# Two buffers for the normed rows of an attention and expert layer, and a new order of scatters, norms and of the expert tail

### What is the reference?

```python
x = x + attention(layernorm(x))          # x [8, 512, 128]; 16 heads of 64; rmsnorm and rope on q and k
x2d = layernorm(x).reshape(4096, 128)
vals, idx = top_k(x2d @ router_w.T + router_b, 2)           # 16 experts
gates = softmax(vals)
pos = running count of tokens of the chosen expert          # in order of tokens
kept = pos < capacity                                       # capacity 640; gates renormed over the kept ones
packed[expert, pos] = x2d[token]                            # 16 x 640 rows
h = gelu(packed @ w1 + b1)                                  # 128 -> 512
y = h @ w2 + b2                                             # 512 -> 128
x = x + sum over the two choices of gate * y[expert, pos]
```

### What does the change do?

`xn2` gets a second buffer, chosen by the batch's parity, and its row numbers advance by 2T in each. The second norm's rows are computed by VectorE in stage 0, behind the projection, and no more by ScalarE in stage 1; the first norm of batch b + 2 moves from stages 1 to 3 into stage 0 too. GpSimd sends one scatter a step in stages 4 to 7, behind the rstd operations, and the other four in the next batch's stage 0; for the last batch but one it sends 1, 1, 3 and 3. `count_places` moves ahead of the peaks of stage 3. In the experts the output tiles are handed on in parts of 2 and 3 (4 and 1 before), the transposes for expert 1 stand behind the first chunk of expert 0, and the last two experts' matmuls are reordered. The final loads are issued together, ahead of all stores, in code written out in full.

```diff
-        xn2 = sb("xn2", [P, TOPK, TPB, ROW])
+        xn2 = sb("xn2", [P, 2, TOPK, TPB, ROW])
...
+PART = 2
+LAST_SENT = (0, 1, 2, 5, 8)
...
 # gpsimd
+                def send(b, items):
+                    if 0 in items:
+                        pool.wait_ge(s_fill, 16 * fills)
+                        pool.wait_ge(s_at, b + 1)
+                        pool.wait_ge(s_rows, b + 1)
+                    for item in items:
+                        scatter_row(nc, packed, xn2[:, b % 2], scatter_at, s_scat, item // TOPK, item % TOPK)
-                    if step.norm(2):
-                        ln_rstd(0, b + 2)
-                    if any(step.at(4 + i) for i in range(TPB)):
-                        scatter_row(nc, packed, xn2, scatter_at, s_scat, step.stage - 4, 0)
...                     # rot addition
+                    if step.norm(0):
+                        ln_rstd(0, b + 2)
+                    if step.at(0):
+                        if b > 0:
+                            send(b - 1, range(4, 8))
+                        ln_rstd(1, b)
...                     # ssv and rstd
-                    if step.at(0):
-                        ln_rstd(1, b)
-                    if any(step.at(4 + i) for i in range(TPB)):
-                        scatter_row(nc, packed, xn2, scatter_at, s_scat, step.stage - 4, 1)
+                    for i in range(TPB):
+                        if step.at(4 + i):
+                            send(b, range(LAST_SENT[i], LAST_SENT[i + 1]) if b == B - 2 else range(i, i + 1))
...
 # vector
+                def ln_apply(w, b, to):
+                    dve.wait_ge(s_lnb[w], b + 1)
+                    for i in range(TPB):
+                        last = v.tensor_scalar(to[:, i, 0:C], row(b, i), lnr[:, w, i:i + 1], lnb[:, w, i:i + 1],
+                                               ALU.mult, ALU.add)
+                    last.then_inc(s_lnx[w], 1)
+                def ln2_apply(b):
+                    wait(dve, s_scat, 16 * TPB * TOPK * (b - 1))
+                    ln_apply(1, b, xn2[:, b % 2, 0])
...                 # place_tokens
                     dve.wait_ge(s_goal, b + 1)
+                    wait(dve, s_scat, 16 * TPB * TOPK * b)
...                 # the steps
+                    if step.at(3):
+                        count_places(b)
                     peaks(1)
+                    if step.norm(0):
+                        dve.wait_ge(s_x, b * 16 + 16 * 3)
+                        ln_stats(0, b + 2)
+                        if b >= 0:
+                            ln1_apply(b + 2)
                     if step.at(0):
                         project_out(b, bank_o[:, :])
+                        dve.wait_ge(s_x2, b + 1)
+                        ln_stats(1, b)
...
-                    if step.at(3):
-                        count_places(b)
                     peaks(2)
...                     # ss
                     if step.at(0):
-                        dve.wait_ge(s_x2, b + 1)
-                        ln_stats(1, b)
+                        ln2_apply(b)
...
-                    if step.norm(1):
-                        dve.wait_ge(s_x, b * 16 + 16 * 3)
-                        ln_stats(0, b + 2)
 # scalar
                     projected(2)
-                    if step.at(1):
-                        ln2_apply(b)
...
-                    if step.norm(3):
-                        act.wait_ge(s_lnT[0], b + 2)
-                        ln_apply(0, b + 2, xn)
 # experts: gpsimd
-                    pool.wait_ge(s_ye, e * 2 + 3)
-                    settle(pool, s_mark)
                     for j in range(SJ):
+                        if j in (0, PART):
+                            pool.wait_ge(s_ye, e * 2 + (2 if j == 0 else 3))
+                            settle(pool, s_mark)
 # experts: tensor
                 slots_in(0, 0)
-                hidden(0, 0, range(FC))
+                hidden(0, 0, (0,))
                 slots_in(1, 1)
+                hidden(0, 0, range(1, FC))
...
                 hidden(E - 1, 1, (0, 1))
-                outputs(E - 2, 0, (0, 1))
+                outputs(E - 2, 0, range(SJ))
                 hidden(E - 1, 1, (2, 3))
-                outputs(E - 2, 0, range(2, SJ))
                 outputs(E - 1, 1, range(SJ))
 # experts: sync
-                for par in range(2):
-                    load_rows(par, par)
-                with sp.Fori(0, B // 2 - 1) as k:
...
+                for b in range(B):
+                    for k in range(TOPK):
+                        sp.dma_start(tiles_of(rows[k], b), results_view[:, k, b]).then_inc(s_back[b], 16)
+                for b in range(B):
+                    sp.wait_ge(s_res, b + 1)
+                    sp.dma_start(out_tiles[:, b], tiles_of(rows[0], b)).then_inc(s_out, 16)
```

More of the change, by code:

```diff
@@ L397, in _ @@
                 g.memset(empty[:, :, C:ROW], NOWHERE).then_inc(s_empty, 1)
-                g.iota(xn2[:, :, :, C:ROW], pattern=[[TOKENS, TOPK], [P, TPB], [0, 1]], base=-T, channel_multiplier=1,
-                       allow_small_or_imprecise_dtypes=True)
+                for par in range(2):
+                    g.iota(xn2[:, par, :, :, C:ROW], pattern=[[TOKENS, TOPK], [P, TPB], [0, 1]], base=(par - 2) * T,
+                           channel_multiplier=1, allow_small_or_imprecise_dtypes=True)
                 g.iota(iota[:, :, :], pattern=[[0, TPB], [1, E]], base=0, channel_multiplier=0,
                        allow_small_or_imprecise_dtypes=True).then_inc(s_const, 1)
-                for step in attention_steps():
-                    n, b = step.number, step.batch
-                    if step.norm(2):
-                        ln_rstd(0, b + 2)
-                    if step.at(4):
+                def send(b, items):
+                    if 0 in items:
                         pool.wait_ge(s_fill, 16 * fills)
@@ L411, in _ @@
                         pool.wait_ge(s_rows, b + 1)
-                    if any(step.at(4 + i) for i in range(TPB)):
-                        scatter_row(nc, packed, xn2, scatter_at, s_scat, step.stage - 4, 0)
+                    for item in items:
+                        scatter_row(nc, packed, xn2[:, b % 2], scatter_at, s_scat, item // TOPK, item % TOPK)
+                for step in attention_steps():
+                    n, b = step.number, step.batch
                     if has_unit(step, 1):
@@ L456, in next_rows, with ln1_apply @@
                 def next_rows(b):
-                    wait(dve, s_scat, 16 * TPB * TOPK * b)
-                    v.tensor_scalar(xn2[:, :, :, C:ROW], xn2[:, :, :, C:ROW], float(T), None, ALU.add).then_inc(s_goal, 1)
+                    goals = xn2[:, b % 2, :, :, C:ROW]
+                    v.tensor_scalar(goals, goals, float(2 * T), None, ALU.add).then_inc(s_goal, 1)
+                def ln_apply(w, b, to):
[4 more added lines that the diff above has]
+                    last.then_inc(s_lnx[w], 1)
+                def ln1_apply(b):
+                    dve.wait_ge(s_lnT[0], b)
+                    ln_apply(0, b, xn)
+                def ln2_apply(b):
+                    wait(dve, s_scat, 16 * TPB * TOPK * (b - 1))
+                    ln_apply(1, b, xn2[:, b % 2, 0])
                 def row(b, i):
@@ L465, in _ @@
                 ln_stats(0, 0)
+                ln_apply(0, 0, xn)
                 def split_weights(p):
@@ L624, in _ @@
                     if step.at(0):
-                        dve.wait_ge(s_x2, b + 1)
-                        ln_stats(1, b)
+                        ln2_apply(b)
+                    if step.norm(0) and b < 0:
+                        ln1_apply(b + 2)
                     if step.at(1):
                         next_rows(b)
-                    if step.norm(1):
-                        dve.wait_ge(s_x, b * 16 + 16 * 3)
-                        ln_stats(0, b + 2)
                     if step.at(2):
@@ L653, in _ @@
                 next_rows(B - 1)
+                ln2_apply(B - 1)
                 add_router_bias(B - 1)
@@ L662, in _ @@
                 a = nc.scalar
[L664 to L675, removed]
                 def copy_rows(b):
                     act.wait_ge(s_lnx[1], b + 1)
-                    a.activation(xn2[:, 1, :, 0:C], xn2[:, 0, :, 0:C], ACT.Copy).then_inc(s_rows, 1)
+                    a.activation(xn2[:, b % 2, 1, :, 0:C], xn2[:, b % 2, 0, :, 0:C], ACT.Copy).then_inc(s_rows, 1)
                 def normed_out(b):
@@ L685, in normed_out @@
                     a.activation(xnT_hi[:, :], bank_m[:, :], ACT.Copy).then_inc(s_xnT, 1)
-                ln_apply(0, 0, xn)
                 act.wait_ge(s_wqkv, 16)
@@ L770, in _ @@
                         copy_rows(b)
-                    if step.norm(3):
-                        act.wait_ge(s_lnT[0], b + 2)
-                        ln_apply(0, b + 2, xn)
                     qk_out(1)
                     exp_tile(3)
-                ln2_apply(B - 1)
                 copy_rows(B - 1)
@@ L947, in _ @@
                     if step.at(1):
```

(44 more changed lines are left out.)

### What did one profiled run look like?

How to read it: one execution, slowest core, us unless ns; L and a number is a source line. 1 busy time by engine, 2 the same in 40 slices (tenths; PEclk the granted TensorE clock), 3 DMA queues, 4 the chain that set the end, 5 groups by cost and what they waited for, 6 DMA issues and landing times. The chain is left out here.

```text
span 1109.3 us, 19907 instructions
## 1 busy us (share of the span) xinstructions
PE 970.5 (87%) x6464; PEld 684.1 (62%) x6464; DVE 768.2 (69%) x2107; ACT 717.9 (65%) x1802; POOL 715.4 (64%) x549
## 2 busy tenths in 40 slices
PE   2879999999999999999999999999998618999960
PEld 2545676657566666666676667656765417898950
DVE  4668878886888798779778886887787214443425
ACT  4558868886887688778768886887676114343413
POOL 4747657796788578857968796689568031555560
PEclk8789999999999999999999999999999958999985
DMA  4940000010011000000100000001001011433317
GB/s 153 324 127 21 30 20 21 25 32 23 20 33 37 21 20 29 31 20 24 39 28 20 25 31 25 21 28 40 19 23 34 20 44 51 115 116 114 122 43 227
DMA packets 68375, 60.83 MB, mean 55 GB/s; under 512 B 11143, under 2 KB 54446, under 8 KB 68032
## 3 DMA queue, kind: packets, MB, share of 16 engines
q1 hardware_dynamic: 63680, 52.12, 15.2%
q0 software_dynamic: 4608, 7.62, 2.0%
HBM read 40.26 MB, written 21.31 MB: 56 GB/s over the span
## 5 line engine op out<-in xcount | busy, mean ns | idle before, releaser
L585 DVE CUSTOM_DVE_ANT_0 bank_s<-bank_s,hidden 128x128 f32<-128x128 f32 (+3 forms) x512 | 237.0, 509 | 108.9 <-PE bank_s L834 108.8
L706 ACT ACTIVATE prob<-bank_s,negm 128x128 f32<-128x128 f32 (+3 forms) x512 | 263.3, 523 | 11.6 <-DVE negm L585 11.6
L436 POOL TENSOR_TENSOR swp<-sc,sinw 128x512 f32<-128x512 f32 x128 | 164.0, 1302 | 79.3 <-DVE sc L645 79.1
L834 PE MATMUL bank_s<-qkT 64*128 64x128 f32 (+3 forms) x1024 | 209.1, 485 | 0.0
L875 PE MATMUL bank_t<-ident,prob 128*128 128x128 f32 x1280 | 189.0, 278 | 5.6 <-DVE probT L564 5.6
L425 POOL TENSOR_TENSOR rstd<-ssv,half 128x16 f32<-128x16 f32 x64 | 186.6, 2916 | 5.0
L729 ACT ACTIVATE raw<-bank_m 128x384 f32<-128x384 f32 x248 | 121.4, 489 | 97.2 <-PE bank_m L856 97.1
L418 POOL TENSOR_TENSOR rot<-rot,swp 128x1024 f32<-128x1024 f32 x64 | 152.1, 2377 | 44.6 <-DVE rot L602 43.4
L875 PEld LDWEIGHTS bank_t<-ident,prob 128*128 128x128 f32 x1280 | 143.9, 141 | 34.1 <-DVE probT L564 15.9
L896 PE MATMUL bank_o<-probT,raw 128*64 128x512 f32 (+3 forms) x1024 | 153.3, 441 | 13.3 <-DVE outT L574 7.7
L896 PEld LDWEIGHTS bank_o<-probT,raw 128*64 128x64 f32 x1024 | 70.2, 137 | 110.9 <-issue 90.9
(11 more groups left out here) (126 smaller groups left out, 1605.1 us busy)
## 6 DMA issues: line engine op xcount, KB each, us to landing
invT<-inverse SPq DMA_DIRECT2D x128, 128.0 KB
w<-in_w SPq DMA_DIRECT2D x32, 256.0 KB, 3.0
packed<-empty SPq DMA_DIRECT2D x10, 516.0 KB, 5.9
xe<-packed SPq DMA_DIRECT2D x16, 322.5 KB, 4.3
results<-empty SPq DMA_DIRECT2D x8, 512.0 KB, 6.9
inverse<-rinvT SPq DMA_DIRECT2D x256, 1.0 KB
rows<-results SPq DMA_DIRECT2D x16, 256.0 KB, 3.4
x<-in_x SPq DMA_DIRECT2D x8, 256.0 KB, 2.8
```

The source lines that it names most:

```text
L436: last = g.tensor_tensor(out=dst[:, :, :, lo:lo + D // 2], in0=src[:, :, :, hi:hi + D // 2], in1=tab[:, :, None, lo:lo + D // 2].to_broadc ...
L585: v.tensor_tensor_reduce(out=bank_s[:, q % 2, h, 0:(q + 1) * P], in0=bank_s[:, q % 2, h, 0:(q + 1) * P], in1=hidden[:, T - (q + 1) * P:T], ...
L706: return a.activation(prob_tile(h, q), bank_s[:, q % 2, h, 0:(q + 1) * P], ACT.Exp, scale=-1.0, bias=negm[:, q, h:h + 1], accum_out=psums[ ...
L834: last = t.matmul(bank_s[:, q % 2, h, 0:keys], qkT[D * h:D * h + D, par, 0, q * P:keys], qkT[D * h:D * h + D, par, 1, 0:keys], start=True, ...
```

### How fast was the old version?

| what | value |
|---|---|
| median of 3 runs | 1112.27 us (1111.48 to 1114.45) |
| the profiled execution: its own time | 1111.03 us |
| its span in the trace | 1109.3 us |
| mean granted clock of TensorE | 0.954 of full speed |
| TensorE (PE) busy | 970.5 us, 87% |
| VectorE (DVE) busy | 768.2 us, 69% |
| ScalarE (ACT) busy | 717.9 us, 65% |
| GpSimd (POOL) busy | 715.4 us, 64% |
| DMA moved | 60.83 MB, mean 55 GB/s |

### Did it help?

Faster: a run takes 1.6% less time than it did.

| | before | after |
|---|---|---|
| median of 4 runs | 1111.88 us (1109.53 to 1114.45) | 1094.95 us (1092.57 to 1095.84) |
| ratio after to before | | 0.9836, 95% interval 0.982 to 0.9852 |
| span of the profiled execution | 1109.3 us | 1092.4 us |
| TensorE busy | 970.5 us, 87% | 971.4 us, 89% |
| VectorE busy | 768.2 us, 69% | 801.7 us, 73% |

The account below looks back on a forecast made before the run. TensorE was taken to bound attention and the middle expert loop, DMA the final stretch. Gains of 14 + 1.3 + 4 + 1.8 + 0.7 = 21.8 us gave 1112.3 to 1090.5; less 1.5 us of gain, 1092 us, range 1084 to 1102.

Parts of the forecast that it names:

- Removed waits in attention: Attention stage, 150 to 845 us: 14 of 18.2 us of three recurring TensorE waits (8.1, 3.8 and 6.3 us) counted as gained.
- What moves into the first step meets slack: First step, during the 7.3 us output projection: POOL idle 7.32 us, VectorE 5.26 us; four scatters of about 1.3 us fit.
- The 6.3 us on the rope addition: Attention: TensorE's 6.3 us wait on POOL's rot goes, as no scatter, such as one of 1.80 us, precedes the addition.
- The forecast "slower" way: POOL late in each first step, some 4 us in seven batches, the end gaining nothing: about 1122 us; chance of slower 0.03.
- The last scatters: POOL's last ten scatters, back to back to 1080.35 us: their queue starts about 1.3 us sooner through earlier first output parts.
- The combination: DMA-bound stretch from 1080 us: sixteen loads issued without waits between take about 24.5 instead of 29 us; 4 us gained.
- The start of the experts: Between experts 0 and 1: reordered transposes of expert 1 save 1.8 us where TensorE waited for VectorE.
- the expert loop: Middle expert loop: TensorE-bound, 18.90 of 20 us, and stays as it is.
- The router tail: Router tail: VectorE's application takes 0.7 us instead of ScalarE's 1.65 us; the sum counts 0.7 us.
- the allowance of 1.5 us: Whole kernel: 1.5 us taken off the summed gain of 21.8 us for things that collide.

### Why was the prediction right in the total and wrong in a step?

The measured outcome, 16.9 us less (1111.9 to 1095.0 us, forecast 1092), has two causes of like size. The first is the attention stage, where recurring waits of TensorE of 13 us in all went and a new one of 7.5 us came: with the new attention stage alone, and the old expert part, the kernel took 1104.8 us against 1113.2 us on the same chip, a ratio of 0.9932 (0.9914 to 0.9951). The rest, 9.1 us by the traces, is the expert part: 2.4 us at its start, 0.9 in its loop, 1.9 in the last scatters and 3.9 in the combination, where the transfers are kept queued.

**Removed waits in attention, forecast 14 of 18.2 us: the large miss.** The batches' output projections moved from 104.3 to 103.8 us apart, and the last one started only 5.7 us sooner. Of that, 1.2 us were there already at the first output projection, ahead of all three waits. Two of the three waits went as forecast: TensorE's 8.1 us on ScalarE's raw copy, and 3.8 us on VectorE's count. With the second norm put back on ScalarE 4.9 us of the first came back: all 1.16 us of it in the two batches without the new wait, 0.51 us in the five with it. Two steps of the argument failed.

- *"What moves into the first step meets slack", four scatters fit.* The sum compared 7.32 us of idle GpSimd time with four scatters of 1.3 us, but left out the order: the first norm's small operations come first (until 469.1 us in one batch), the scatters then run to 474.57 us, and the second norm's statistics were ready at 472.2 us. GpSimd's next results, the norm's scale and the rstd, are late by some 2 us, and TensorE waits 1.5 us in each of five batches, 7.5 us in all. This was shown, not only argued: with two of the four scatters moved to the next two steps this wait was gone, and the kernel took 1084.8 us, 10 us less (about 8 us of it the wait, 2 us the clock, see below). With the norm taken off VectorE instead, the wait stayed, at 1.5 us a batch. And in the changed kernel itself the batch without scatters and the batch without a first norm ahead of them have no such wait.
- *The 6.3 us on the rope addition go because no scatter stands ahead of it.* They stayed at 6.1 us. The scatter was moved ahead of the sine product, from which the same addition hangs. It takes 1.99 us there, not 1.03 to 1.8. With these scatters left out for six batches the wait was gone, and the kernel took 1078.2 us (it sends 24 of 64 scatters less, so this is no price for moving them).

What went of the waits was therefore 8.1 + 3.8 + 1.2 us, 13.1 in all; 7.5 us of new wait and about 2 us of lower clock came, which leaves 3.5 us. Between the first and the last output projection 4.5 us were gained; the last 1 us I can't place. The forecast "slower" way, GpSimd late in each first step by 4 us, named the right mechanism; its size was 1.5 us, and I gave it too little weight in the likeliest case.

The lower clock is a drop to the lower of TensorE's two levels for 3.4 us, from 687.3 us; the batch in which it lies took 105.2 us instead of 103.9, which is 1.3 us. A second one, from 840.9 us, cost 0.8 us. The kernel before had none between 150 and 870 us. The first begins 0.2 us behind the end of the new wait of 1.5 us. With the old expert part and the same attention code it stands behind the same wait in the same batch (105.3 us), and with the final loads paced behind the same wait in another (from 375.4 us, in a batch of 105.2 us). The kernel with two scatters moved, which no longer has this wait, had no such drop, but neither had the one with the second norm on ScalarE, which has the wait; and the drop follows one of the five waits and not the others. So the drops come where TensorE has just waited; that the wait brings them on isn't shown.

**The last scatters, forecast 1.3 us: 1.9 us.** The traces fit the mechanism: the queue of scatters starts sooner because each expert's first two tiles are handed on alone, and it stays the bound, with one scatter every 1.28 us to the end. No experiment takes this edit apart from the others of the expert part.

**The combination, forecast 4 us: 3.9 us.** (The forecast's own figures, 29 and 24.5 us, give 4.5 us.) The DMA share rose from 0.78 to 0.98 in it. With the loads paced as before, but in written-out code, the stretch took 26.6 us, against 23.7 and 27.6 us: by these traces 2.9 us are the order of the transfers and 1.0 us the code, which I had not thought of. Four traces with the loads together have 23.7 to 24.8 us and two with the old code 27.6 and 28.4 us, so the 1.0 us is within the difference of like traces.

**The start of the experts, forecast 1.8 us: 2.4 us**, and the expert loop, forecast 0: 0.9 us. In the five traces with the new expert part the start took 8.3 to 9.2 us, against 10.8 us before, and the loop 128.7 to 130.0 us, against 130.5 us; so the start gained 1.6 to 2.4 us, and the 0.9 us of the loop is within the difference of like traces. Neither was looked into further.

**The router tail, forecast 0.7 us: 0.5 us.** VectorE's four applications take 1.12 us; ScalarE's took 1.65 us. Another 1.6 us, which the forecast did not have, came between the last unit and the end of its output projection. In both kernels TensorE falls once to the lower of its two levels there: before, it fell in the projection (9.04 us for 64 matmuls), after, in the value matmuls (4.07 us instead of 2.37), which overlap a wait for a transfer, and the projection takes 7.41 us. Both stretches come behind short waits of TensorE (1.16 us ahead of the slow value matmuls, 2.36 us ahead of the slow projection), but the kernel before had the same 1.16 us ahead of value matmuls that ran in 2.37 us. In four of the five experiments it fell as after, in the one without the scatters of stages 4 to 7 as before, so the changed code doesn't settle where it falls.

So the total was within the range in part by luck: a miss of 9.5 us in attention (14 forecast, 4.5 gained between the first and the last output projection) was made smaller by the allowance of 1.5 us, by 1.2 us gained ahead of the first output projection, by 1.6 us from the place where the clock fell, and by 2.1 us more than forecast in the start, the loop and the last scatters of the experts.

### What carries over to other kernels?

Idle time of an engine is slack only if it lies ahead of the next result that others wait for: write down, for the queue in its order, when the inputs are ready and when the results are due, and only then add work. An engine with in-order issue that feeds two others needs its short, late-ready operations ahead of bulk work such as scatters, or the bulk cut so that it ends when they become ready. A wait that goes by moving an operation past the waiting one comes back if the operation lands ahead of another link of the same chain; follow the chain one link further.

### What did the hardware show that I had not expected?

A scatter issued by GpSimd takes 0.97 us alone. Issued 0.16 us after VectorE has begun a product of two tensors in SBUF (1.22 us), it takes 1.99 us and ends 0.93 us behind it; and VectorE's cosine product, with two tensors in SBUF as well, takes 2.65 to 2.67 us where it starts 1.6 us ahead of the end of GpSimd's sine product, 1.77 us where it starts 0.7 us ahead of it, and 1.17 us at the shortest. Without the scatters the long ones are absent (at most 1.78 us from 150 us on). The shortest one (at 49.95 us) also starts inside a sine product, and there it is GpSimd's that gets long: its two parts take 3.58 us instead of 2.52. The Trainium skill, "GPSIMD Engine Reference", section "Specifications", says that GpSimd's SBUF interfaces are shared with VectorE and that there is contention with VectorE instructions that have two SBUF inputs; the trace agrees, with these durations. By the traces the two seem to go one after the other and not side by side.

Sixteen loads of 256 KB took one engine's queue 12.27 us to issue (1068.73 to 1081.00 us), so all stores waited behind them, from the first result (1074.74 us) to 1081.05 us, and the DMA share of the stretch was 0.98 nevertheless.
